# Dense layers with host-transposed weights, a last attention head finished in two halves, and the last bias added by VectorE instead of GpSimd

## What was changed

The host lays W1 to W4 out transposed, in two arrays (`w_14`, and `w_23` with the three hidden biases as columns). They are loaded into the two buffers of score rows in the last head, one when the head before it is done with its buffer and the other when the last masks are made. The 20 weight transposes, the bias transpose and the copies out of PSUM go; the split into high and low parts now reads SBUF. The first half of the last head is divided in the last head's seventh step, the second half is only drained before the barrier, and its seven VectorE operations and one ScalarE exponential are put between the first steps of `mlp`; the transposes of tile 8 wait for them. Warm-up matmuls are added, 8 ahead of the first transposes and 3 behind each of the first four tiles. The b4 addition goes from GpSimd (4 operations of 4 tiles) to VectorE (16 operations of one tile), the residual rows lie where the mask was, and the output is stored in 8 pieces of 512 KB instead of 4 of 1024 KB.

```diff
--- before.py
+++ after.py
@@ -48,7 +48,7 @@
 def attention(nc, tag, H, D, UNITS, m_chunks, dve_tiles, first_dve_tiles, mask, v, sc, small, g, s_rows, s1_rows, t_buf, u_buf, s1,
-              parts, sums, ident, ps, sem, e_col=None, mean=None, v_sum=None, prefetch=(), prefetch_late=()):
+              parts, sums, ident, ps, sem, e_col=None, mean=None, v_sum=None, prefetch=(), prefetch_mid=(), prefetch_late=()):
@@ -153,10 +153,13 @@
                     sp.wait_ge(t_ready, 2 * CHUNKS * m + CHUNKS * (b + 1))
                     load(2 * m + 2 + b, b)
+            sp.wait_ge(t_ready, CHUNKS * (H - 1))
+            for dst, src in prefetch_mid:
+                sp.dma_start(dst, src).then_inc(prefetched, 16)
             sp.wait_ge(t_ready, CHUNKS * H)
             for dst, src in prefetch_late:
                 sp.dma_start(dst, src).then_inc(prefetched, 16)
-            sp.wait_ge(prefetched, 16 * (len(prefetch) + len(prefetch_late)))
+            sp.wait_ge(prefetched, 16 * (len(prefetch) + len(prefetch_mid) + len(prefetch_late)))
         @block.gpsimd
         def _(pool):
@@ -222,7 +225,6 @@
                         unit(m + 1, b, half)
             if mean is not None:
                 exp_output(H - 1, part=0)
-                exp_output(H - 1, part=1)
         @block.vector
         def _(dve):
@@ -445,6 +447,8 @@
                         u = 2 * UNITS * m + UNITS * b + half - 1
                         for g in range(NG):
                             drain(u, (half - 1) % UNITS, g, mean is not None and first and b == 1 and half == 0)
+                    if mean is not None and not after and n == 6:
+                        normalise(m, b, part=0)
                     if before and n == 1:
                         normalise(*head_before, steps=(0,))
                     elif before and n == 2:
@@ -469,13 +473,16 @@
                     head(m + 1, b)
             for b in range(2):
                 head(PAIRS - 1, b, last=True)
-            for part in range(2):
-                if UNITS == 1 or part == 1:
-                    for group in range(2):
-                        drain(UNITS * H - 1, UNITS - 1, group + (2 * part if UNITS == 1 else 0))
-                normalise(PAIRS - 1, 1, part=part)
-                if mean is not None:
-                    elu(PAIRS - 1, 1, part=part)
+            if mean is None:
+                for part in range(2):
+                    for group in range(2 * part, 2 * part + 2):
+                        drain(H - 1, 0, group)
+                    normalise(PAIRS - 1, 1, part=part)
+            else:
+                elu(PAIRS - 1, 1, part=0)
+                for group in range(2):
+                    drain(UNITS * H - 1, 1, group)
+                dve.wait_ge(group_free, NG * UNITS * H + NG)
         @block.tensor
         def _(pe):
@@ -1190,16 +1197,21 @@
                              stop=True).then_inc(top_spread, 1)
-def mlp(nc, tag, x, x2_dram, out, raw, wT, b_rows, b_col, b4, v, enc_parts, o, o_parts, ident,
-        ps, sem):
+def mlp(nc, tag, x, x2_dram, out, raw_14, raw_23, wT, b4, v, enc_parts, o, o_parts, sums, ratio, mean, e_col, one_minus_e, ident, ps, sem):
+
+
+
     CT = 4
+    D, H, LAST = 64, 8, 7
+    D1 = D + 1
     x_loaded = [sem(f"{tag}_x_loaded{c}") for c in range(4)]
-    b_ready = sem(tag + "_b_ready")
-    w_turned = sem(tag + "_w_turned")
     w_high = sem(tag + "_w_high")
-    w_ready = sem(tag + "_w_ready")
+    w_low = sem(tag + "_w_low")
+    tail = sem(tag + "_tail")
+    exp_ready = sem(tag + "_exp_ready")
+    v_ready = sem(tag + "_v_ready")
     turned = sem(tag + "_turned")
     enc_high = sem(tag + "_enc_high")
     enc_low = sem(tag + "_enc_low")
@@ -1211,11 +1223,15 @@
     y_ready = sem(tag + "_y_ready")
     stored = sem(tag + "_stored")
     W1, W2, W3, W4 = 0, 1024, 1280, 1536
+    raw = [raw_14[:, 0:F], raw_14[:, F:2 * F], raw_23[:, 0:F], raw_14[:, 2 * F:3 * F], raw_14[:, 3 * F:4 * F]]
     HALVES = (2, 1, 2)
     BANK = ((2, 3), (4,), (6, 5))
     BIAS = (0, 2, 3)
     BANK4 = (5, 7)
     wH, wL = wT
+    b_col = raw_23[:, F:F + 5]
+    its = slice(NT // 2, NT)
+    nt = NT // 2
     def w_at(start, n):
         return wH[:, start:start + n], wL[:, start:start + n]
@@ -1245,18 +1261,11 @@
                 sp.dma_start(x[:, 4 * c:4 * c + 4, :],
                              x2_dram[c * 512:(c + 1) * 512, :].rearrange("(t p) f -> p t f", p=P)
                              ).then_inc(x_loaded[c], 16)
-            for c in range(4):
-                sp.wait_ge(y_ready, CT * (c + 1))
-                sp.dma_start(out[c * 512:(c + 1) * 512, :].rearrange("(t p) f -> p t f", p=P),
-                             x[:, 4 * c:4 * c + 4, :]).then_inc(stored, 16)
-            sp.wait_ge(stored, 64)
-
-        @block.gpsimd
-        def _(pool):
-            for c in range(4):
-                pool.wait_ge(x_loaded[c], 16)
-                nc.gpsimd.tensor_tensor(x[:, CT * c:CT * c + CT, :], x[:, CT * c:CT * c + CT, :],
-                                        b4[:, :].unsqueeze(1).to_broadcast([P, CT, F]), ALU.add).then_inc(xb_ready, 1)
+            for c in range(8):
+                sp.wait_ge(y_ready, 2 * (c + 1))
+                sp.dma_start(out[c * 256:(c + 1) * 256, :].rearrange("(t p) f -> p t f", p=P),
+                             x[:, 2 * c:2 * c + 2, :]).then_inc(stored, 16)
+            sp.wait_ge(stored, 128)
         @block.scalar
         def _(act):
@@ -1278,14 +1287,18 @@
                     for to in (o[n], o_parts[n][0]):
                         act.activation(to[:, h, :], ps[:, BANK[n][h], :], ACT.Relu, bias=bias).then_inc(high[n], 1)
-            for it in (0, 1):
+            def weights(k):
+                act.activation(wH[:, rows(k, F)], raw[k], ACT.Copy).then_inc(w_high, 1)
+
+            weights(0)
+            enc(0)
+            weights(1)
+            for it in range(1, CT):
                 enc(it)
-            for k in range(5):
-                act.wait_ge(w_turned, k + 2)
-                act.activation(wH[:, rows(k, F)], ps[:, 2 + k, :], ACT.Copy).then_inc(w_high, 1)
-            for it in (2, 3):
-                enc(it)
-            act.wait_ge(b_ready, 1)
+            for k in range(2, 5):
+                weights(k)
+            act.wait_ge(tail, 7)
+            act.activation(sums[:, its, D1 + 1:2 * D1], sums[:, its, 0:D], ACT.Exp).then_inc(exp_ready, 1)
             run(enc, hidden, lambda it: None)
         @block.vector
@@ -1303,20 +1316,48 @@
                                             ALU.subtract).then_inc(low[n], 1)
             def fourth(it):
+                dve.wait_ge(x_loaded[it // CT], 16)
+                nc.vector.tensor_tensor(x[:, it, :], x[:, it, :], b4[:, :], ALU.add).then_inc(xb_ready, 1)
                 dve.wait_ge(l4, it + 1)
-                dve.wait_ge(xb_ready, it // CT + 1)
+                dve.wait_ge(xb_ready, it + 1)
                 nc.vector.tensor_tensor(x[:, it, :], ps[:, BANK4[it % 2], :], x[:, it, :], ALU.add).then_inc(y_ready, 1)
-            dve.wait_ge(w_turned, 1)
-            nc.vector.tensor_copy(b_col[:, :], ps[:, 7, 0:5]).then_inc(b_ready, 1)
-            for it in (0, 1):
-                enc(it)
-            for k in range(5):
+            def weights(k):
                 dve.wait_ge(w_high, k + 1)
-                nc.vector.tensor_tensor(wL[:, rows(k, F)], ps[:, 2 + k, :], wH[:, rows(k, F)].bitcast(fp32),
-                                        ALU.subtract).then_inc(w_ready, 1)
-            for it in (2, 3):
-                enc(it)
+                nc.vector.tensor_tensor(wL[:, rows(k, F)], raw[k], wH[:, rows(k, F)].bitcast(fp32),
+                                        ALU.subtract).then_inc(w_low, 1)
+
+            weights(0)
+            nc.vector.tensor_tensor(sums[:, its, D1:2 * D1], sums[:, its, D1:2 * D1],
+                                    ratio[:, its, LAST:H].to_broadcast([P, nt, D1]), ALU.mult).then_inc(tail, 1)
+            enc(0)
+            dve.wait_ge(tail, 1)
+            nc.vector.tensor_tensor(sums[:, its, 0:D1], sums[:, its, 0:D1], sums[:, its, D1:2 * D1], ALU.add).then_inc(tail, 1)
+            enc(1)
+            weights(1)
+            dve.wait_ge(tail, 2)
+            nc.vector.reciprocal(sums[:, its, D1:D1 + 1], sums[:, its, D:D1]).then_inc(tail, 1)
+            nc.vector.tensor_tensor(sums[:, its, D1 + 1:2 * D1],
+                                    mean[:, LAST * D:H * D].unsqueeze(1).to_broadcast([P, nt, D]),
+                                    e_col[:, its].unsqueeze(2).to_broadcast([P, nt, D]), ALU.mult).then_inc(tail, 1)
+            dve.wait_ge(tail, 4)
+            nc.vector.tensor_tensor(sums[:, its, D1:D1 + 1], sums[:, its, D1:D1 + 1],
+                                    one_minus_e[:, its].unsqueeze(2), ALU.mult).then_inc(tail, 1)
+            enc(2)
+            enc(3)
+            dve.wait_ge(tail, 5)
+            nc.vector.tensor_tensor(sums[:, its, 0:D], sums[:, its, 0:D],
```

(70 more changed lines are left out.)

## The program it belongs to

```python
h = jnp.maximum(_layernorm(x, axis=-1), 0.0)
x = x + _L0_gnn_ref(h, adj, L0_gnn_W_seq, ...)
h = jnp.maximum(_layernorm(x, axis=-1), 0.0)
x = x + _L1_gnn_ref(h, adj, L1_gnn_W, ...)

def _L1_gnn_ref(x, adj, W, a1, a2, W1, b1, W2, b2, W3, b3, W4, b4):
    Wh = jnp.einsum('nf,hfd->hnd', x, W)
    e_src = jnp.einsum('hnd,hd->hn', Wh, a1)
    e_dst = jnp.einsum('hnd,hd->hn', Wh, a2)
    e = jax.nn.leaky_relu(e_src[:, :, None] + e_dst[:, None, :], ALPHA)
    e = jnp.where(adj[None] > 0, e, NEG)
    att = jax.nn.softmax(e, axis=-1)
    h = jnp.einsum('hnm,hmd->hnd', att, Wh)
    h = jax.nn.elu(h)
    enc = jnp.transpose(h, (1, 0, 2)).reshape(x.shape[0], -1)
    out = jax.nn.relu(enc @ W1.T + b1)
    out = jax.nn.relu(out @ W2.T + b2)
    out = jax.nn.relu(out @ W3.T + b3)
    return out @ W4.T + b4
```

## Baseline

| what | value |
|---|---|
| median of 3 runs | 1161.7 us (1159.04 to 1165.07) |
| the profiled execution | 1161.75 us, its span 1160.0 us |
| TensorE busy, VectorE, ScalarE, GpSimd | 1099.8, 968.8, 839.4, 60.1 us |
| granted TensorE clock, mean of the span | 0.972 of full speed |
| warm-up matmuls (L562), ns min/median/max, x100 | 274/346/582 |
| stores of the output, 4 of 1024 KB each, issue to landing | 4.3 us median |
| loads of the residual rows in `mlp`, 4 of 1024 KB | 10.3 us median |

### One profiled run, no edit

The page is one execution under the profiler, slowest core; times in us unless marked ns, Lnnn a source line. Parts: engine busy times, 40 slices in busy tenths (PEclk is TensorE's granted clock), DMA queues, the critical chain, the costliest instruction groups (busy, mean ns, idle before and its releaser), DMA issues. The chain is left out here.

```text
span 1160.0 us, 31838 instructions
## 1 busy us (share of the span) xinstructions
PE 1099.8 (95%) x14053; PEld 1067.2 (92%) x14053; DVE 968.8 (84%) x1067; ACT 839.4 (72%) x754; POOL 60.1 (5%) x69
## 2 busy tenths in 40 slices
PE   7989899999999999999799988999999999997697
PEld 7989899999999999999689978999999999997585
DVE  4768999999999999997687758898898898895653
ACT  4878999999999999992233348786876966950452
POOL 1100000000000000000012230000000000000600
PEclk8999899999999999999799999999999999999898
DMA  9934111111111111100122200110101001001312
GB/s 354 334 112 162 39 38 39 38 38 39 38 38 38 38 42 47 47 18 3 37 92 73 77 30 25 38 35 4 38 1 38 38 1 38 1 2 59 141 37 109
DMA packets 22441, 70.17 MB, mean 60 GB/s; under 512 B 2854, under 2 KB 4139, under 8 KB 17451
## 3 DMA queue, kind: packets, MB, share of 16 engines
q1 hardware_dynamic: 22314, 68.23, 16.3%
HBM read 59.64 MB, written 8.59 MB: 59 GB/s over the span
## 5 line engine op out<-in xcount | busy, mean ns | idle before, releaser
L532 PE MATMUL ps<-a0parts,a0t_buf 128*128 128x99 bf16 (+1 forms) x4096 | 450.4, 225 | 7.1 <-DVE sums L349 5.8
L206 ACT ACTIVATE a0t_buf<-s,a0shift 128x2048 int8<-128x2048 f32 x222 | 423.0, 1989 | 12.1 <-PE ps L533 10.3
L532 PEld LDWEIGHTS ps<-a0parts,a0t_buf 128*128 128x128 fp8e4 x4096 | 383.8, 96 | 9.6 <-issue 9.0
L532 PE MATMUL ps<-a1parts,a1t_buf 128*128 128x195 bf16 x2048 | 362.0, 250 | 3.2 <-issue 3.2
L533 PE MATMUL ps<-a1parts,a1u_buf 128*128 128x195 bf16 x2048 | 362.0, 249 | 0.0
L206 ACT ACTIVATE a1t_buf<-s,a1shift 128x1024 int8<-128x1024 f32 x253 | 264.7, 1134 | 1.3 <-ACT a1shift L192 1.2
L533 PE MATMUL ps<-a0parts,a0u_buf 128*128 128x99 bf16 x2560 | 241.3, 207 | 0.0
L533 PEld LDWEIGHTS ps<-a0parts,a0u_buf 128*128 128x128 fp8e4 x2560 | 235.8, 96 | 0.0
L533 PE MATMUL ps<-a0parts,mask 128*128 128x99 bf16 x1536 | 216.2, 208 | 0.0
L532 PEld LDWEIGHTS ps<-a1parts,a1t_buf 128*128 128x128 fp8e4 x2048 | 197.0, 96 | 3.6 <-issue 3.6
L533 PEld LDWEIGHTS ps<-a1parts,a1u_buf 128*128 128x128 fp8e4 x2048 | 196.8, 96 | 0.0
(11 more groups left out here) (175 smaller groups left out, 1346.3 us busy)
## 6 DMA issues: line engine op xcount, KB each, us to landing
s<-s_rows SPq DMA_DIRECT2D x22, 1024.0 KB, 4.9
t_adj<-in_adj_t SPq DMA_DIRECT2D x16, 1024.0 KB, 7.5
t_xs<-in_x SPq DMA_DIRECT2D x16, 256.0 KB, 5.2
m_xs<-in_x SPq DMA_DIRECT2D x16, 256.0 KB, 2.8
x<-m_xs SPq DMA_DIRECT2D x16, 256.0 KB, 2.0
p_x<-x SPq DMA_DIRECT2D x4, 1024.0 KB, 10.3
out<-p_x SPq DMA_DIRECT2D x4, 1024.0 KB, 4.3
t_wt<-in_wt_seq SPq DMA_DIRECT2D x1, 1024.0 KB, 6.3
```

The lines of the kernel that those rows point to most:

```text
L206: act.activation(t_buf[:, half, jt, :].bitcast(i8), s1[:, b, half * QN:(half + 1) * QN], ACT.Sign, bias=shift[:, 0, b, jt:jt + 1], scale=- ...
L532: nc.tensor.matmul(out_t, t_tile, t_values, start=(jt == 0 and first_in_bank), stop=False)
```

## On the chip

The edit saved 1.3% of the run time.

The changed kernel takes 1145.05 us (median of 4 runs, 1143.93 to 1149.37) against 1160.37 us before (4 runs), a ratio of 0.9867 with the 95% interval 0.984 to 0.9894: faster by 1.3%, 15.3 us between the medians.

The account below looks back on a forecast made before the run. TensorE was taken as the limit only from the first chunk's layer 3 on, with slowly filling dense layers before it. 4.6 + 5.5 + 1.5 + 0.5 = 12.1 us, less 0.5, taken as 11.7: 1150.0 us, range 1146.0 to 1154.5.

Parts of the forecast that it names:

- The first step: Start of the dense layers: tail moved behind the barrier and transposes gone, less give-backs; layer 1 starts 4.6 us sooner.
- The second step: Layers 1 to 3, first chunk: without GpSimd's b4 additions layer 2 starts 5.5 us sooner; half clock to layer 3, 1.5 us.
- The third step: Behind 1098 us: VectorE's 16 extra additions, 11 us, fit with perhaps 0.5 us of new waits; smaller last stores, under 1 us.
- The strongest way to the other side: Dense layers: b4 additions delay twelve tiles 1 us each, low clock in layer 1 some 5 us; 1167 us; slower had 0.02.

## Review

### Why the prediction was right in direction and too small in size

**The main cause of the outcome is that GpSimd no longer adds b4 while VectorE works.** With the whole change kept and only these additions put back on GpSimd, the kernel takes 1162.86 us, a ratio of 1.0004 (0.9988 to 1.0019) to the kernel before: nothing is left of the gain. Moved alone in the kernel before, they are worth 6.4 us (1154.85 us). The other parts build on a free VectorE: with the last head's tail (its last divide, the part of the nodes without neighbours, and ELU) put back ahead of the barrier the changed kernel takes 1150.6 us, so moving it is worth 5.6 us, and the smaller last store is worth 1.5 us in the trace. 6.4 + 5.6 + 1.5 = 13.5 us, of 15.3 between the medians (the interval of the ratio is 12.3 to 18.6 us at 1160.37). It isn't a plain sum, since taking the additions off GpSimd is worth 6.4 us in the kernel before and 17.8 us in the changed one. With the additions back on GpSimd in the changed kernel, they start 6.8 us behind the last head's last copy out of PSUM instead of 13.1, and the tail lies where they run: four VectorE operations wait instead of two, and moving the tail costs what it gains.

**The mechanism**, in the profile before: GpSimd makes four additions of some 4.7 us each from 1078.04 us on. VectorE's two subtractions of layer 1 (the first dense layer of the first four tiles), 0.69 us each, take 3.62 and 4.98 us. Both groups, and the third addition alone (shortest, median and longest ns, first and last start us):

```profile
L1302 DVE TENSOR_TENSOR p_o<-p_o x2: 3624/4302/4979, 1084.1 to 1087.6; 128x512 fp32r<-128x512 f32 x2
```

```profile
L1258 POOL TENSOR_TENSOR p_x<-p_x,s x4: 4576/4756/4990, 1078.0 to 1092.0; 128x2048 f32<-128x2048 f32 x4
```

```profile
L1258 POOL TENSOR_TENSOR p_x<-p_x,s x1: 4937/4937/4937, 1087.1 to 1087.1; 128x2048 f32<-128x2048 f32 x1
```

The second and the third GpSimd addition end at 1087.1 and 1092.0 us, and the subtractions 0.6 us behind them. So each waits for the running GpSimd instruction to end and then runs at full speed. Cutting the same additions into 16 of about 1.3 us bears it out: the two subtractions take 0.72 and 0.91 us, none of the next four over 1.80, and the kernel takes 1156.04 us. With the additions back in the changed kernel, even a product over 128x8 takes 4.35 us. The Trainium skill (SBUF — State Buffer, section "SBUF: two separate sides") says that the port pair that both engines use is "an exclusive lock, not a bandwidth split", that a VectorE operation with two SBUF inputs contends for it, and that the later one waits out the whole instruction; all three traces agree, with the numbers just given.

**The first step, layer 1 starting 4.6 us sooner, was right**: it starts 9.86 us behind the last drain (VectorE's last copy of attention sums out of PSUM) instead of 14.72, 4.86 us sooner. Its parts were right too: the tail ahead of the barrier was taken as 5.6 us and measured as 5.6, and what is saved by the weight transposes that go is given back: with the tail put back, layer 1 starts 15.53 us behind the drain, no sooner than before. It counted seven VectorE operations in the tail, which has nine, but read its time from where the last one ends. The kernel without these warm-ups starts layer 1 another 2.85 us sooner and takes 1.69 us more to layer 2; it measures 1145.34 us, not told apart from the changed kernel's 1145.05.

**The second step, the stall of 5.5 us from GpSimd's additions and 1.5 us of half clock behind it, was right**: 5.29 us were saved between layers 1 and 2, and 1.34 us between layers 2 and 3. With the additions alone moved they were 5.09 and 1.27 us.

**The third step failed: it put everything behind layer 3 at nothing, half a microsecond of new waits against half a microsecond of shorter stores.** Its steady stretch, where TensorE never idles, runs from layer 3 of the first four tiles to the last four tiles. Measured behind the start of layer 3 are 3.36 us:

- The stores were mis-sized. From the last addition to the end it takes 3.20 us instead of 4.71, and with 4 stores of 1024 KB again 4.70. That is 1.5 us, not 0.5: the two latencies, 4.3 and 2.8 us, differ by more than a third.
- The new waits didn't come. VectorE's share grew from 50% to 68% of the steady stretch, TensorE stayed busy in all of it, and from layer 3 to the last four tiles it takes 0.52 us less, not 0.5 more. Most of the 0.52 us is layer 1's 24 matmuls in three chunks, 5.22 us each time against 5.37, whose cause is open. It is not the additions': the changed kernel with them back on GpSimd is as quick there (48.89 us against 49.06), and the kernel before with them on VectorE isn't (49.66 against 49.58).
- 1.33 us are the clock in the last four tiles, and that they are the change's is not shown. TensorE idles ahead of them, 2.54 us before and 2.13 us after. Before, the first tile's matmuls then came every 0.43 us, at the low level of 1.2 GHz; after, every 0.23 us, at 2.4 GHz. But the high level also followed with the additions cut in 16 pieces (2.54 us idle), with the additions alone moved (2.23), with the tail put back (2.12) and with 4 stores (2.13), and the low one without warm-ups (2.13) and with the additions back on GpSimd (2.56). There is one trace of each. The granted clock is the number behind the five busy times, 0.51 and 1.00:

The kernel before, first tile of the last four:

```profile
1147.40:1150.33 2.93, 2.92 (x7) 2.35 (x8) 0.00 (x0) 0.00 (x0) 0.00 (x0) 0.51 0.17 62
```

The changed kernel, the same tile:

```profile
1132.50:1134.20 1.70, 1.66 (x7) 1.40 (x8) 0.59 (x1) 0.00 (x0) 0.00 (x0) 1.00 0.30 113
```

So the forecast of 11.7 us (its terms add up to 11.6) lacked 1 us for the stores and 1 us for waits that never came; with these it is 13.7 us, beside 13.5 from the experiments. Taken off the 1161.7 us that the forecast started from, that is 1148.0 us, inside the range. The other 3 us down to 1145.05 have no shown cause in the change: 1.3 us are the clock in the last four tiles, the last drain ended 2.85 us sooner in the profiled execution, and the median rests on 4 runs from 1143.93 to 1149.37 us. Between executions the last drain alone ends up to 5 us apart, so a range that ended 4 us below the centre was narrow on that side, and that the time fell just outside it is in part chance.

**The strongest way to the other side** was layer 1 at low clock and a wait for the additions on each of twelve tiles. Neither showed: layer 1 ran at full clock in the changed kernel, TensorE was busy in all of the steady stretch, and in the last four tiles, where the chain now runs through VectorE's additions, one tile takes 1.39 us against 1.40 before.

### What to carry to other kernels

A GpSimd operation over SBUF is not free for being off the critical path: in these traces VectorE operations with two SBUF inputs waited for the end of the running instruction, however small they were. Look for VectorE operations many times over their usual duration whose ends follow those of GpSimd's; if the work must stay there, cut it short (16 pieces gave 5.2 us where moving it gave 6.4, in runs whose intervals overlap), and move it before packing more VectorE work into the same stretch. At the end of a kernel, the last store's own size is on the path: halving it from 1024 to 512 KB gave 1.5 us.

### What was not expected of the hardware

- VectorE's wait does not depend on how much it reads: a product over 128x8 took 4.35 us and a subtraction over 128x512 5.00 us, and both ended with the GpSimd instruction that they met or 0.5 us behind it. A reciprocal with one operand, and two subtractions with one operand from PSUM, took 0.19 us, and 1.28 us together, beside the same GpSimd instructions.
- The wait goes both ways: with the additions cut in 16, a GpSimd addition took 1.25 to 1.30 us, and 1.73 to 1.75 us when a VectorE subtraction got ahead of it.
- Ahead of the last four tiles TensorE idled 2.12 to 2.56 us in all eight traces. The low clock followed in three of them and the high one in five, and the length of the gap doesn't tell which: 2.13 and 2.54 us were each followed by either.
- The 24 matmuls of a layer 1 in the steady stretch take 5.37 us from the first start to the last in the kernel before, and 5.22 to 5.23 us in the changed one, at the same full clock. The two other kernels that turn the weights on TensorE have 5.37 as well, and the four other variants of the changed kernel 5.21 to 5.24, among them those with the additions back on GpSimd, with the tail back and with 4 stores, so none of these three parts causes it. The way the weights get there, and where the weights and the residual rows lie, were not tried alone.
